# Second softmax of a graph network: node scores put at each run's first row and carried along by scans, in place of a score stage

## The diff under test

The score stage is gone. A new DRAM table heads_of holds four floats for each row of by_dst; it is cleared during the first softmax. Each node's scores (four types, four heads) are written to the first row of its run by indirect DMAs of GpSimd, one for each window and type: those of the first 24 windows during the node stage, those of the other 25 at the start of the second softmax. The row of each run comes from base2, with a value out of bounds for an empty run. The second softmax reads the 8 floats a row straight from by_dst, loads heads_of beside them, carries the scores along each run with a scan, adds the source part and applies the leaky step. The rest of the softmax is as before, with one more exchange of carries between partitions.

```diff
@@ -105,6 +105,7 @@
     FEAT = D + H1
     YROW = FEAT + 4
     ZROW = H1 + 4
+    HEAD_PARTS = next(k for k in range(1, H1 * RUN) if H1 * RUN % k == 0 and H1 * RUN // k <= PAY)
     KEYS2 = WINDOWS * R
     KEYS = KEYS2 + WINDOWS
     assert HE == 8 and R == 4 and H1 == 4 and D == P and YROW == PAY
@@ -115,6 +116,7 @@
     values = nc.dram_tensor("values", [NPOS + GROUP, D], F32).ap()
     scores = nc.dram_tensor("scores", [NPOS + GROUP, SROW], F32).ap()
     by_dst = nc.dram_tensor("by_dst", [NPOS + SPARE_TILES * P, YROW], F32).ap()
+    heads_of = nc.dram_tensor("heads_of", [NPOS, H1], F32).ap()
     alphas = nc.dram_tensor("alphas", [NPOS + GROUP, ZROW], F32).ap()
 
     names = [0]
@@ -155,6 +157,7 @@
     row1 = sb(whole, [P, R])
     base1 = sb(whole, [P, WINDOWS])
     base2 = sb(whole, [P, KEYS2])
+    head_at = sb(whole, [P, KEYS2], I32)
     lists = sb(whole, [97, TILES * GROUPS], I32)
     window1, window2 = [lists[p:p + 1, :].rearrange("a (g j) -> a g j", j=TILES) for p in (0, 32)]
     clear2 = sb(whole, [1, WINDOWS + SPARE_TILES], I32)
@@ -588,6 +591,17 @@
                     v.tensor_scalar(sum_start[n][:, :], spread_start[:, :], float(TILES_MAX), None,
                                     ALU.min).then_inc(used, 1)
                     dve.wait_ge(used, n + 1)
+    with ExitStack() as st:
+        empty = sb(st, [P, KEYS2])
+        emptied = sem("emptied")
+        with nc.Block() as block:
+
+            @block.vector
+            def _(dve):
+                v = nc.vector
+                v.tensor_scalar(empty[:, :], count_dst[:, :], 0.5, NOWHERE, ALU.is_lt, ALU.mult).then_inc(emptied, 1)
+                dve.wait_ge(emptied, 1)
+                v.tensor_tensor(head_at[:, :], base2[:, :], empty[:, :], ALU.add)
     counts.close()
 
     def window_of(engine, window, i):
@@ -1029,10 +1043,11 @@
                 pipelined(pe, GROUPS, [turn_edges, project, turn_product, score], DEEP)
     tables0.close()
 
-    def segment_softmax(table, width, heads, seg, self_minus, beside=None):
-
-
-        in_runs = table[0:NPOS, :].rearrange("(p t) c -> p t c", p=P)
+    def segment_softmax(table, width, heads, seg, self_minus, beside=None, heads_too=False):
+
+
+        source = by_dst[0:NPOS, D:YROW] if heads_too else table[0:NPOS, :]
+        in_runs = source.rearrange("(p t) c -> p t c", p=P)
         flat = table[0:NPOS, :].rearrange("(p t) c -> p (t c)", p=P)
         PARTS_IN = 4
         LEAD, TAIL_RUN = 0, 1
@@ -1053,6 +1068,9 @@
             carry_t = sb(st, [heads, 2, P])
             carry = sb(st, [P, 2, heads])
             onward = sb(st, [P, heads])
+            if heads_too:
+                head = sb(st, [P, RUN, heads])
+                head_loaded = sem("head_loaded")
             ps_ends = ps(st, [heads, 4, P])
             ps_carry = ps(st, [P, 2, heads])
             filled = sem("filled")
@@ -1083,6 +1101,10 @@
                     for k in range(PARTS_IN):
                         sp.dma_start(data[:, cuts[k]:cuts[k + 1], :], in_runs[:, cuts[k]:cuts[k + 1], :]
                                      ).then_inc(loaded[k], 16)
+                    if heads_too:
+                        sp.wait_ge(heads_early, EARLY * R * 16)
+                        sp.wait_ge(heads_late, (WINDOWS - EARLY) * R * 16)
+                        sp.dma_start(head[:, :, :], heads_of.rearrange("(p t) h -> p t h", p=P)).then_inc(head_loaded, 16)
                     sp.wait_ge(filled, 1)
                     sp.dma_start(seg_before[1:P, :], in_runs[0:P - 1, RUN - 1, seg:seg + 1],
                                  allow_slow_non_contiguous=True).then_inc(seams_loaded, 16)
@@ -1094,6 +1116,9 @@
 
                 @block.gpsimd
                 def _(pool):
+                    if heads_too:
+                        for w in range(EARLY, WINDOWS):
+                            place_heads(pool, w, heads_late)
                     for h in range(heads):
                         pool.wait_ge(peak_ready, h + 1)
                         pool.tensor_tensor(data[:, :, h], data[:, :, h], whole_seg[h % 2][:, :],
@@ -1117,7 +1142,7 @@
 
                 @block.tensor
                 def _(pe):
-                    for n in range(2):
+                    for n in range(3 if heads_too else 2):
                         pe.wait_ge(ends_ready, n + 1)
                         for k in range(4):
                             last = nc.tensor.transpose(ps_ends[:, k, :], ends[:, k, :], ident[:, :])
@@ -1177,17 +1202,11 @@
                     v.tensor_scalar(mask[LEAD][:, :], segs, segs[:, 0:1], LOW, ALU.not_equal, ALU.mult)
                     then(v.tensor_scalar(mask[TAIL_RUN][:, :], segs, segs[:, RUN - 1:RUN], LOW, ALU.not_equal, ALU.mult))
                     v.tensor_reduce(through[:, 1, 1:2], same_b, AX_X, ALU.min)
-                    for k in range(2):
-                        for h in range(heads):
-                            then(v.tensor_tensor_reduce(scanned_f[:, :], data[:, :, h], mask[1 - k][:, :], 1.0, LOW,
-                                                        ALU.add, ALU.max, ends[:, k, h:h + 1]))
-                    then(v.tensor_scalar(through[:, 0, :], through[:, 1, :], 1.0, -LOW, ALU.subtract, ALU.mult))
-
-                    def carries(n, start, op):
+                    def carries(turn, n, start, op):
 
                         v.tensor_copy(ends[:, 2, :], through[:, n, 0:1].to_broadcast([P, heads]))
                         v.tensor_copy(ends[:, 3, :], through[:, n, 1:2].to_broadcast([P, heads])).then_inc(ends_ready, 1)
-                        dve.wait_ge(ends_turned, n + 1)
+                        dve.wait_ge(ends_turned, turn + 1)
                         then(v.tensor_copy(ends_t[:, :, :], ps_ends[:, :, :]))
                         v.tensor_tensor_scan(chain[:, 0, :], ends_t[:, 2, :], ends_t[:, 0, :], start, op[0], op[1])
                         v.tensor_tensor_scan(chain[:, 1, ::-1], ends_t[:, 3, ::-1], ends_t[:, 1, ::-1], start,
@@ -1195,11 +1214,31 @@
                         then(v.memset(carry_t[:, :, :], start))
                         v.tensor_copy(carry_t[:, 0, 1:P], chain[:, 0, 0:P - 1])
                         v.tensor_copy(carry_t[:, 1, 0:P - 1], chain[:, 1, 1:P]).then_inc(carry_ready, 1)
-                        dve.wait_ge(carry_turned, n + 1)
+                        dve.wait_ge(carry_turned, turn + 1)
                         then(v.tensor_copy(carry[:, :, :], ps_carry[:, :, :]))
 
+                    if heads_too:
+                        dve.wait_ge(head_loaded, 16)
+                        then(v.memset(ends[:, 1, :], 0.0))
+                        for h in range(heads):
+                            then(v.scalar_tensor_tensor(scanned_f[:, :], mask[TAIL_RUN][:, :], 0.5 * LOW, head[:, :, h],
+                                                        ALU.is_gt, ALU.mult, accum_out=ends[:, 0, h:h + 1]))
+                        carries(0, 1, 0.0, (ALU.mult, ALU.add))
+                        for h in range(heads):
+                            then(v.tensor_tensor_scan(scanned_f[:, :], same_f, head[:, :, h], carry[:, 0, h:h + 1],
+                                                      ALU.mult, ALU.add))
+                            then(v.tensor_tensor(scanned_f[:, :], scanned_f[:, :], data[:, :, h], ALU.add))
+                            then(v.scalar_tensor_tensor(data[:, :, h], scanned_f[:, :], SLOPE, scanned_f[:, :],
+                                                        ALU.mult, ALU.max))
+
+                    for k in range(2):
+                        for h in range(heads):
+                            then(v.tensor_tensor_reduce(scanned_f[:, :], data[:, :, h], mask[1 - k][:, :], 1.0, LOW,
+                                                        ALU.add, ALU.max, ends[:, k, h:h + 1]))
+                    then(v.tensor_scalar(through[:, 0, :], through[:, 1, :], 1.0, -LOW, ALU.subtract, ALU.mult))
+
                     then(v.tensor_scalar(link[:, :], link[:, :], 1.0, -LOW, ALU.subtract, ALU.mult))
-                    carries(0, LOW, (ALU.add, ALU.max))
+                    carries(heads_too + 0, 0, LOW, (ALU.add, ALU.max))
                     for h in range(heads):
                         then(v.tensor_tensor_scan(scanned_f[:, :], same_f, data[:, :, h], carry[:, 0, h:h + 1],
                                                   ALU.add, ALU.max))
@@ -1221,7 +1260,7 @@
                             then(v.scalar_tensor_tensor(scanned_f[:, :], grown[h % 2][:, :], 1.0, mask[1 - k][:, :],
                                                         ALU.mult, ALU.mult, accum_out=ends[:, k, h:h + 1]))
                         v.sem_inc(summed, 1)
-                    carries(1, 0.0, (ALU.mult, ALU.add))
+                    carries(heads_too + 1, 1, 0.0, (ALU.mult, ALU.add))
                     for h in range(heads):
                         dve.wait_ge(exponent, heads + h + 1)
```

(65 more changed lines are left out.)

## The program it belongs to

```python
    src_feat = x_rel[edge_types, src]
    dst_feat = x_rel[edge_types, dst]
    a = attn[edge_types]
    cat = jnp.concatenate([src_feat, dst_feat], axis=-1)
    alpha = jnp.sum(cat * a, axis=-1)
    alpha = jnp.where(alpha > 0, alpha, NEG_SLOPE * alpha)
    seg = edge_types * N + dst
    m = jax.ops.segment_max(alpha, seg, num_segments=S)
    alpha_exp = jnp.exp(alpha - m[seg])
    denom = jax.ops.segment_sum(alpha_exp, seg, num_segments=S)
    w = alpha_exp / denom[seg]
    msg = (src_feat * w[..., None]).reshape(E, H * D)
    out = jax.ops.segment_sum(msg, dst, num_segments=N)
```

## The kernel as it stood

| | before |
|---|---|
| median of 3 runs | 9836.72 us (9830.91 to 9862.46) |
| the profiled execution's own time | 9847.88 us |
| its span | 9846.3 us |
| PE busy | 7993.2 us (81%) |
| DVE busy | 6833.7 us (69%) |
| POOL busy | 6357.0 us (65%) |
| ACT busy | 3274.3 us (33%) |
| DMA packets | 2207414, 1253.70 MB |

### Its profile

The page is one execution under the profiler, slowest core; times in us unless marked ns, Lnnn a source line. Parts: engine busy times, 40 slices in busy tenths (PEclk is TensorE's granted clock), DMA queues, the critical chain, the costliest instruction groups (busy, mean ns, idle before and its releaser), DMA issues. The chain is left out here.

```text
span 9846.3 us, 253964 instructions
## 1 busy us (share of the span) xinstructions
PE 7993.2 (81%) x66907; PEld 7042.7 (72%) x66908; DVE 6833.7 (69%) x12881; ACT 3274.3 (33%) x10678; POOL 6357.0 (65%) x5980
## 2 busy tenths in 40 slices
PE   6989999999979999999604777988888885882677
PEld 4669999999968888888603665977777775551565
DVE  9989999999845555555497994433333333998899
ACT  0137777777733333333221002222222221222000
POOL 1237777777777777777537991777777776001777
PEclk8889999999989999999857998999999998555999
DMA  6843333333368888888705771222222221442777
GB/s 191 249 123 102 103 102 105 105 104 105 105 186 219 219 220 219 220 219 220 206 21 171 201 202 29 59 58 58 58 58 58 58 58 45 23 23 35 185 186 180
DMA packets 2207414, 1253.70 MB, mean 127 GB/s; under 512 B 1125526, under 2 KB 2014699, under 8 KB 2205904
## 3 DMA queue, kind: packets, MB, share of 16 engines
q1 hardware_dynamic: 1191266, 532.29, 21.0%
q0 software_dynamic: 212416, 558.32, 18.4%
q10 hardware_dynamic: 803630, 161.82, 8.1%
HBM read 745.07 MB, written 510.05 MB: 127 GB/s over the span
## 5 line engine op out<-in xcount | busy, mean ns | idle before, releaser
L1564 POOL DMA_INDIRECT by_dst<-sb x1660 | 1681.1, 1013 | 710.5 <-issue 505.4
L693 POOL DMA_INDIRECT by_src<-sb x1612 | 1608.3, 998 | 552.3 <-issue 473.0
L911 POOL DMA_INDIRECT sb<-kv_table,sb x1660 | 1569.6, 946 | 522.3 <-issue 463.5
L1590 PE MATMUL ps<-sb 128*128 x13280 | 1601.4, 279 | 364.5 <-ACT sb L1612 364.0
L1590 PEld LDWEIGHTS ps<-sb 128*128 128x128 f32 x13280 | 1526.3, 190 | 453.7 <-issue 453.7
L1321 PE MATMUL ps<-sb 128*128 128x128 f32 x7216 | 1028.0, 286 | 572.4 <-DVE sb L1299 270.8
L1321 PEld LDWEIGHTS ps<-sb 128*128 128x128 f32 x7216 | 875.8, 192 | 724.4 <-POOL sb L1284 349.4
L1284 POOL TENSOR_TENSOR sb<-sb 128x512 f32<-128x512 f32 x902 | 1195.2, 1346 | 200.2 <-DMA sb<-by_dst 158.9
L788 PE MATMUL ps<-sb 128*128 128x49 f32 (+1 forms) x6448 | 1264.5, 311 | 0.0
L1299 DVE SCALAR_TENSOR_TENSOR sb<-sb 128x512 f32<-128x512 f32 x902 | 1220.0, 1353 | 0.1
L972 DVE TENSOR_TENSOR sb<-sb,ps 128x1024 f32<-128x1024 f32 x415 | 506.8, 1221 | 999.9 <-DMA sb<-kv_table,sb 984.0
(11 more groups left out here) (240 smaller groups left out, 16035.4 us busy)
## 6 DMA issues: line engine op xcount, KB each, us to landing
sb<-values SPq DMA_DIRECT2D x451, 256.0 KB, 3.1
sb<-by_dst SPq DMA_DIRECT2D x451, 256.0 KB, 3.5
by_src<-sb POOLq DMA_DIRECT2D x83, 1360.0 KB
sb<-by_src SPq DMA_DIRECT2D x415, 272.0 KB
values<-sb ACTq DMA_DIRECT2D x415, 256.0 KB
sb<-in_edge_attr SPq DMA_DIRECT2D x381, 256.0 KB
sb<-kv_table,sb POOLq DMA_INDIRECT x1660
by_dst<-sb POOLq DMA_INDIRECT x1660
```

Of the source, the lines that this page charges most:

```text
L693: pool.indirect_dma_start(by_src[:, :], bass.IndirectOffsetOnAxis(ap=index[:, slot, j:j + 1], axis=0), rows[:, slot, j, :], None, bounds_c ...
L911: pool.indirect_dma_start(kv[:, slot, j, :], None, kv_table[:, :], bass.IndirectOffsetOnAxis(ap=target[:, slot, j:j + 1], axis=0)).then_in ...
L1564: pool.indirect_dma_start(by_dst[:, :], bass.IndirectOffsetOnAxis(ap=index[:, slot, j:j + 1], axis=0), rows[:, slot, j, :], None, bounds_c ...
L1590: last = nc.tensor.matmul(ps_feat[slot % 2][:, j, 0:FEAT], pick[:, slot % 2, t, j * P:(j + 1) * P], features[:, bass.ds(w[j], 1), t, :].re ...
```

## Measured

Faster: a run takes 4.1% less time than it did.

The changed kernel takes 9435.77 us (median of 4 runs, 9424.51 to 9451.64) against 9834.34 us before: a ratio of 0.959, 95% interval 0.957 to 0.9611, or 399 us less. The profiled execution took 9426.63 us with a span of 9425.0 us; it lies near the lower end of its kernel's runs, that of before (9847.88 us) above its median, so the two spans differ by 421.3 us.

A forecast was written before the change was run, and what follows sets the result against it. The score stage, alone between barriers with VectorE busy 575.6 of 598.6 us, was taken as wholly on the path. 9836.7 - 598.6 + 140 + 55 + 10 gave about 9445 us; contention made it 9455, range 9400 to 9550.

The forecast's parts named there:

- Removing the stage takes 598.6 us off the path: Score stage, alone between two barriers: no other engine's later work overlaps it, so its whole 598.6 us goes.
- Masks can begin after some 160 us instead of 20: 140 us lost: Second softmax's start: masks wait for input in small pieces, then head table (about 10 us) and seams; 140 us lost.
- the load of 32-byte pieces: Second softmax's input from rows of by_dst: 120 us of pure packet time, about 145 us at the share of 0.83.
- the 10 us that the forecast added for contention: Second softmax: contention between puts and load, for which the forecast said 9455 us where the sum gave about 9445.
- 130 us [of puts], hidden under the load or nearly: Start of second softmax: GpSimd issues the 100 late puts beside the input's load, 130 us, hidden or nearly.
- 55 us in all: VectorE's new work in the second softmax, on the path: masked sums, scans, strided passes, one carry exchange; 55 us.
- About 10 us: First softmax: clearing the head table adds 3.4 MB beside its load, costing about 10 us.
- The early puts: Node stage: 96 puts need 125 us, start with windows scored over 163 us, so they stay hidden.
- The way to end slower: Second softmax's input: small packets do not overlap, 415 portions take 830 us, time about 10115 us; chance of slower 0.04.

## Afterwards

### Why the prediction came out close, and where its terms were off

The main cause of the gain is that the score stage stood alone between two barriers: removing it took its whole length off the path. In the trace it lasted 598.6 us; put back into the changed kernel, it lasted 599.6 us and cost 596.4 us of the median time (585.5 us, with each median taken against the kernel before beside it). The additions gave back about a third of that, and the result is 9435.8 us, where 9455 us was forecast (range 9400 to 9550).

- "Removing the stage takes 598.6 us off the path": held. What follows began 10.3 us behind the last scattering put, where the score stage had begun 9.3 us behind it.
- "Masks can begin after some 160 us instead of 20: 140 us lost": the direction held, the size did not. The masks are VectorE's first work along the whole input of the second softmax, and wait for the input and for the seams, two loads of one tag a partition behind it. They begin at 143.0 us in place of 20.6, so 122.3 us are lost. The mis-sized term is the load of 32-byte pieces, put at 145 us by dividing its packet time of 120 us by the share of 0.83 that a contiguous load had shown. It took 126.5 us beside the puts and 126.6 us with the late puts left out. So the 10 us that the forecast added for contention between the two did not occur either. That 126.5 us lies so near is in part luck: the times of its packets, taken as 120 us from the score stage's small transfers, came to 207 us in the long ones (163.7% of 126.5 us) and overlapped, so neither the sum nor the share carried over.
- "130 us [of puts], hidden under the load or nearly": this step named the wrong one as last. With the load 18 us shorter than forecast, the last put starts 2 us behind it, and the load of the head table waits for the puts. Neither can be called the cause alone. With a contiguous input, there after 18.9 us, the masks still began at 142.7 us; without the late puts at 136.2 us; with both gone at 28.0 us, and the kernel took 9332.4 us in place of 9435.8. The forecast sum survived this because both end within 3 us of each other.
- "55 us in all" for VectorE's new work: 57.1 us in the trace, and 59.5 us of the median time when it was left out. Durations of like instructions on tiles of the same shape and stride carried over.
- "About 10 us" for clearing the head table: 11.9 us in the trace of the first softmax, not tested alone. The size came out by luck, as the way was another: the clear took 66.1 us to land, most of it hidden, the large input landed as before (4902.5 us against 4901.2), and two loads of a few bytes behind it, the seams, waited 14.4 us in place of 2.7.
- The early puts stayed hidden, as forecast: with them the node stage lasted 150.6 us, without them, before the change, 165.6 us, and the difference follows the granted clock: 60 matmuls in 20 us at 1.00, 40 at 0.50.
- The way to end slower, that small packets would not overlap (2.0 us for each 512), did not occur. The rows of before spoke against it already: 415 loads of 2.0 us one after another would have needed 830 us, and the score stage that held them lasted 598.6 us. Its 10115 us also takes off the whole 160 us of the forecast wait, where the head table and the seams, some 15 us, would have stayed. Within a transfer of 53,120 packets, 512 take 0.3 us (31 us x 512 / 53120).

The number of pieces, and not the bytes, makes this load long: 6.80 MB came in 212,544 packets in 126.5 us, and from a contiguous region in 576 packets in 18.9 us. The Trainium skill ("DMA: Bandwidth & Descriptors", section "Measured (HBM→SBUF, 128 partitions, SWDGE, issued from GpSimd)") puts the floor of a 4 KB transfer down to its 64 packets, at about 10.5 ns each. An estimate by that figure, 212,544 such packets one behind the other, would be 2,232 us. The trace does not agree: this load, which SP issued, took 0.6 ns a packet over all engines (126.5 us / 212544), and the measurement decides.

What the forecast could not see is the spread from the granted clock. The node stage ran between 150.6 and 185.5 us in seven profiled executions, by how long it stayed at 1.2 GHz. So of the 421.3 us between the two profiled spans, 15.0 us lie in that stage, within what its clock makes of it from one execution to the next, and are not counted as a merit of the change; the medians, 399 us apart, are the better measure.

### What to carry to other kernels

A stage that stands alone between barriers is worth its whole length, and a forecast goes by what its removal hands to the next stage: here a load that was packed becomes one of 212,480 small pieces. Where two waits of like length run side by side, take both away in one trial; each alone will look worthless (6.8 and 0.3 us here, 115.0 us together). Loads of a few bytes that gate an engine should not stand behind a wait they do not need, nor beside a bulk clear: the seams stood in SP's queue behind the wait for the puts, and beside the clear they waited 14.4 us in place of 2.7 by the traces. No run moved them.

### What the hardware showed that was not expected

- The times of small packets are no constant price: the same pieces took 20.1% of sixteen engines over 598.6 us in small transfers (120 us), and 163.7% over 126.5 us (207 us) in four long ones, where packets overlap. The elapsed time of 126.5 us was close to the first sum, but no run here shows why.
- With the clear of heads_of ahead of it, ACT's chain of clears in the first softmax took 205.1 us in place of 162.1. That used up ACT's slack: VectorE now waited 0.22 us for the first exponentials. By this trace a longer chain would have shown in the time; no run tried it.
- TensorE's granted clock rose from 0.50 to 1.00 (1.2 to 2.4 GHz) at quite different points of the same node stage, with the engine busy about 15 of every 20 us while it was at the lower level: before 6000 us in the changed kernel's profiled execution, between 6080 and 6100 us in the one with the score stage put back.
